# Attention scores in row tiles, four units at a time, with every engine's order in the attention chunks rewritten

## What was changed

A batch's scores are 16 matmuls of 32 rows, each in its own row tile of TensorE, and a unit is now a row tile: the heads whose number leaves the same remainder by four, in one of four banks. The mask goes into each bank in a matmul of its own ahead of them. The keys are kept plain (kT) and no block-diagonal copy is made or zeroed. Eight turned units are kept instead of six. Values 1 to 3 of a chunk go into the output bank, of which there is one instead of two. Projections 2 and 3 and weighing 3 of a chunk are issued in the next chunk. The loops over the unit number are replaced by written-out orders on TensorE, ScalarE, VectorE and GpSimd; the last chunk has one of its own.

```diff
-    KEEP = HP + 2
+    KEEP = 2 * HP
...
-        nmx = sb("nmx", [P, DEEP, HP], F32)
+        nmx = sb("nmx", [P, HP, KC], F32)
...
-        keys_b = staging[:, 0:KC * CB * HP * S].rearrange("p (m i j s) -> p m i j s", m=KC, i=CB, j=HP)
+        kT = staging[:, 2 * 3 * 1024 - KC * CT:].rearrange("p (m t) -> p m t", m=KC)
...
-        score_b, turn_b, out_b, misc_b = banks[0:3], banks[3:5], banks[5:7], banks[7]
+        score_b, turn_b, out_b, misc_b = banks[0:4], banks[4:6], banks[6], banks[7]
...
-            nc.gpsimd.memset(staging[:, 3 * 1024:], 0.0).then_inc(keys_zeroed, 1)
...
             def keep(c, t):
-                m, bank = t // 2, score_b[(NT + t) % DEEP]
+                m, bank = t // 2, score_b[t % HP]
                 if t % 2 == 0:
-                    for j in range(HP):
-                        r = slice(j * HD, (j + 1) * HD)
-                        ins = copy(keys_b[r, m, :, j, :], bank[r, 0:CT].rearrange("p (i s) -> p i s", i=CB))
+                    ins = copy(kT[:, m, :], bank[:, 0:CT])
...
             def keep_values(c, i):
-                copy(v[0:S, i].rearrange("p h d -> p (h d)"), turn_b[i % 2][0:S, :]).then_inc(v_done.sem, 1)
+                copy(v[0:S, i].rearrange("p h d -> p (h d)"), (out_b if i else turn_b[0])[0:S, :]).then_inc(v_done.sem, 1)
...
-                nc.tensor.matmul(score_b[b][0:S, 0:HP * S], eye[0:S, 0:S], mask[0:S].unsqueeze(1).to_broadcast([S, HP, S]),
-                                 start=True, stop=False)
-                nc.tensor.matmul(score_b[b][0:S, 0:HP * S], qT[:, m, i * S:(i + 1) * S],
-                                 keys_b[:, m, i].rearrange("p j s -> p (j s)"), start=False, stop=True).then_inc(s_ready.sem, 1)
+            def mask_scores(c, n):
+                i, r = n // HP, n % HP
+                if i == 0:
+                    pe.wait_ge(kq_done.sem, kq_done.after(c, KC + 1 + r))
+                else:
+                    pe.wait_ge(exp_done.sem, exp_done.after(c, n - HP + 1))
+                nc.tensor.matmul(score_b[r][0:S, 0:KC * S], eye[0:S, 0:S], mask[0:S].unsqueeze(1).to_broadcast([S, KC, S]),
+                                 start=True, stop=False, skip_group_check=True)
+
+            def scores(c, i):
+                t = slice(i * S, (i + 1) * S)
...
+                for m in range(KC):
+                    for r in range(HP):
+                        p = slice(r * HD, (r + 1) * HD)
+                        ins = nc.tensor.matmul(score_b[r][0:S, m * S:(m + 1) * S], qT[p, m, t], kT[p, m, t], start=False,
+                                               stop=m == KC - 1, tile_position=(r * HD, 0), skip_group_check=True)
+                ins.then_inc(s_ready.sem, 1)
...
             def weigh(c, i):
                 pe.wait_ge(pT_copied.sem, pT_copied.after(c, HP * (i + 1)))
-                pe.wait_ge(x1_done.sem, x1_done.after(c, i - 1))
+                if i == 0:
+                    pe.wait_ge(v_done.sem, v_done.after(c, CB))
+                pe.wait_ge(x1_done.sem, x1_done.after(c, i))
...
+            def attend(c, first):
+                mask_scores(c, 1)
+                mask_scores(c, 2)
+                mask_scores(c, 0)
+                mask_scores(c, 3)
+                scores(c, 0)
+                if not first:
+                    project(c - 1, 2)
...
+                turn_chunk(c + 1, 0)
+                turn_probs(c, 0)
+                if not first:
+                    weigh(c - 1, 3)
+                mask_scores(c, 5)
+                mask_scores(c, 4)
+                turn_probs(c, 1)
+                turn_chunk(c + 1, 1)
+                mask_scores(c, 6)
+                mask_scores(c, 7)
+                scores(c, 1)
+                if not first:
+                    project(c - 1, 3)
+                turn_probs(c, 2)
+                turn_probs(c, 3)
...
+                turn_probs(c, 10)
+                mask_scores(c, 15)
+                scores(c, 3)
...
+                keys_or_queries(c + 1, 0)
+                turn_probs(c, 11)
+                turn_probs(c, 12)
...
+                turn_probs(c, 15)
+                keys_or_queries(c + 1, 4)
+                keys_or_queries(c + 1, 5)
+                keys_or_queries(c + 1, 6)
+                keys_or_queries(c + 1, 7)
+                values(c + 1, 0)
```

More of the change, by code:

```diff
@@ L504, in store_scale @@
                                     ).then_inc(tok_scattered.sem, 16)
[L506 to L521, removed]
+            def attend(c, first):
+                normalise_tokens(c + 1, 0)
+                scale_probs(c, 0)
+                scale_probs(c, 1)
+                normalise_tokens(c + 1, 1)
+                scale_probs(c, 2)
+                normalise_tokens(c + 1, 2)
+                normalise_tokens(c + 1, 3)
+                scale_probs(c, 3)
+                scale_probs(c, 4)
+                scale_probs(c, 5)
+                scale_probs(c, 6)
+                scale_probs(c, 7)
+                if not first:
+                    normalise_rows(c - 1, 0)
+                    normalise_rows(c - 1, 1)
+                    normalise_rows(c - 1, 2)
+                    normalise_rows(c - 1, 3)
+                scale_probs(c, 8)
+                scale_probs(c, 9)
+                scale_probs(c, 10)
+                scale_probs(c, 11)
+                scale_probs(c, 12)
+                scale_probs(c, 13)
+                scale_probs(c, 14)
+                scale_probs(c, 15)
                 if not first:
@@ L666, in exp_logits @@
                 nc.scalar.activation(ex_t[:], whole.logits, ACT.Exp, scale=-1.0).then_inc(ex_t_done.sem, 1)
[L668 to L698, removed]
@@ new lines, in exponentials @@
+            def exponentials(c, n):
+                act.wait_ge(max_done.sem, max_done.after(c, n + 1))
+                act.wait_ge(probs.sem, probs.after(c, n - 2 + 1))
+                for h in range(KC):
+                    ins = nc.scalar.activation(pr[0:S, n % 2, h, :], score_b[n % HP][0:S, h * S:(h + 1) * S], ACT.Exp,
+                                               bias=nmx[0:S, n % HP, h:h + 1],
+                                               accum_out=tot[0:S, n % HP, h:h + 1])
+                ins.then_inc(exp_done.sem, 1)
@@ new lines, in attend @@
+            def attend(c, first):
+                exponentials(c, 0)
+                exponentials(c, 1)
+                split_token(c + 1, 0)
+                exponentials(c, 2)
+                exponentials(c, 3)
+                if not first:
+                    split_output(c - 1, 3)
+                split_token(c + 1, 1)
+                exponentials(c, 4)
+                exponentials(c, 5)
+                exponentials(c, 6)
+                keep_values(c, 1)
+                exponentials(c, 7)
+                keep_values(c, 2)
+                split_token(c + 1, 2)
+                keep_values(c, 3)
+                split_output(c, 0)
+                exponentials(c, 8)
+                split_token(c + 1, 3)
+                exponentials(c, 9)
+                exponentials(c, 10)
+                split_context(c + 1)
+                exponentials(c, 11)
+                split_output(c, 1)
+                if not first:
+                    keep_normed(c - 1, 0)
+                    keep_normed(c - 1, 1)
+                exponentials(c, 12)
+                exponentials(c, 13)
+                if not first:
+                    keep_normed(c - 1, 2)
+                exponentials(c, 14)
+                if not first:
+                    keep_normed(c - 1, 3)
+                exponentials(c, 15)
+                keep(c + 1, 0)
+                if not first:
+                    exp_logits(c - 1)
+                keep(c + 1, 1)
+                keep(c + 1, 2)
+                split_output(c, 2)
+                keep(c + 1, 3)
+                keep(c + 1, 4)
+                keep(c + 1, 5)
+                keep(c + 1, 6)
+                keep(c + 1, 7)
+                keep_values(c + 1, 0)
@@ L928, in settled, with choose_all @@
                 step(c, part, k)
-            def spare(c, k):
-                if k < CHOOSE_STEPS:
+            def choose_all(c):
+                for k in range(CHOOSE_STEPS):
                     settled(choose, c, whole, k)
[L935 to L941, removed]
-                    norm_step(norm2, part, last_parts[0].batches)
@@ L944, in attend, with place_all, first_rows_norm @@
-            def attend(c, first, last):
-                if not last:
-                    for i in range(CB):
-                        stats(c + 1, i)
-                    for part in range(NORM_STEPS):
-                        norm_step(norm1, part)
-                    dve.sem_inc(ln1_ready.sem, 1)
+            def place_all(c):
+                for k in range(PLACE_STEPS):
+                    settled(place, c, whole, k)
+            def first_rows_norm(c, quarter):
+                if quarter == 0:
+                    chain.settle()
```

(241 more changed lines are left out.)

359 lines of the change are left out of this document (204 added, 155 removed).

## The computation

```python
x = x + tanh(g_xattn[0]) * xattn(layernorm(x), ctx, Wq, Wkv, Wout)
x = x + tanh(g_ffn[0]) * ffn(layernorm(x), router_w, gate_w, up_w, down_w)

def xattn(q, latent, Wq, Wkv, Wout):          # b=16, sq=100, sk=361
    qp = q @ Wq.T
    k, v = split(latent @ Wkv.T)              # 16 heads of 32 each
    scores = einsum('bhqd,bhkd->bhqk', qh, kh) / sqrt(32)
    attn = softmax(where(tril, scores, finfo.min))   # so only 100 of 361 keys count
    return (attn @ vh) @ Wout.T

def ffn(x, router_w, gate_w, up_w, down_w):   # 8 experts, 512 -> 1024 -> 512
    route = sigmoid(x @ router_w); e = argmax(route)
    return (silu(x @ gate_w[e]) * (x @ up_w[e])) @ down_w[e] * max(route)
```

## Where the time went without the edit

| | |
|---|---|
| median of 3 runs | 557.0 us |
| profiled execution, its own time | 552.4 us |
| its span | 550.6 us |
| mean granted TensorE clock | 0.968 |
| TensorE busy | 500.4 us (91%) |
| VectorE busy | 349.9 us (64%) |
| ScalarE busy | 303.0 us (55%) |
| GpSimd busy | 186.6 us (34%) |

### Profiler output for the unedited kernel

The page is one execution under the profiler, slowest core; times in us unless marked ns, Lnnn a source line. Parts: engine busy times, 40 slices in busy tenths (PEclk is TensorE's granted clock), DMA queues, the critical chain, the costliest instruction groups (busy, mean ns, idle before and its releaser), DMA issues.

```text
span 550.6 us, 11536 instructions
## 1 busy us (share of the span) xinstructions
PE 500.4 (91%) x3787; PEld 421.5 (77%) x3787; DVE 349.9 (64%) x745; ACT 303.0 (55%) x855; POOL 186.6 (34%) x212
## 2 busy tenths in 40 slices
PE   0999999999999999966689999999999999999991
PEld 0976686678666866645589999999999999999980
DVE  3678567756885566887265666757666665766731
ACT  0799658874796579422154455454554554545530
POOL 5534304731573047332521322234122331321311
PEclk9999999999999999995599999999999999999997
DMA  8500032103311031082457667778667698677610
GB/s 199 176 2 2 17 91 89 61 18 91 90 44 30 15 91 61 18 294 72 106 148 258 196 207 231 238 217 258 211 208 226 197 288 235 193 227 222 216 45 29
DMA packets 58910, 77.30 MB, mean 140 GB/s; under 512 B 5074, under 2 KB 40506, under 8 KB 58880
## 3 DMA queue, kind: packets, MB, share of 16 engines
q1 hardware_dynamic: 53728, 66.90, 40.3%
q0 software_dynamic: 5152, 10.03, 6.4%
HBM read 67.76 MB, written 10.34 MB: 142 GB/s over the span
## 4 chain that ended last, share of the span: by engine, by line
PE 69%; issue 8%; DVE 7%; ACT 6%; POOL 4%; DMA 3%; DVEq 0%; ACTq 0%; SPq 0%; POOLq 0%
PE bank L1155 20%; PE bank L1157 20%; PE bank L1156 20%; ACT pr L675 3%; POOL pn L513 3%; PE bank L1250 2%; DMA staging<-in_L_xattn_Wq 2%; PE bank L1240 2%; PE bank L1411 1%; PE bank L1259 1%; PE bank L1176 1%; ACT staging L619 1%; DVE pT L977 1%; PE bank L1300 1%; DVE nmx L968 1%
## 5 line engine op out<-in xcount | busy, mean ns | idle before, releaser
L1155 PE MATMUL bank<-x_hi,gu_hi 128*128 128x224 f32 x512 | 143.1, 280 | 2.7 <-ACT qT L751 1.4
L1156 PE MATMUL bank<-x_lo,gu_hi 128*128 128x224 f32 x512 | 141.0, 275 | 0.0
L1157 PE MATMUL bank<-x_hi,gu_lo 128*128 128x224 f32 x512 | 140.8, 275 | 0.0
L1155 PEld LDWEIGHTS bank<-x_hi,gu_hi 128*128 128x128 f32 x512 | 99.1, 194 | 4.5 <-DVE x_lo L788 1.6
L1156 PEld LDWEIGHTS bank<-x_lo,gu_hi 128*128 128x128 f32 x512 | 99.2, 194 | 1.0
L1157 PEld LDWEIGHTS bank<-x_hi,gu_lo 128*128 128x128 f32 x512 | 99.2, 194 | 0.0
L675 ACT ACTIVATE pr<-bank,nmx 100x100 f32<-100x100 f32 x256 | 85.6, 374 | 13.8 <-DVE nmx L968 9.1
L788 DVE TENSOR_TENSOR gu_lo<-staging,gu_hi 128x1024 fp32r<-128x1024 f32 x64 | 76.8, 1221 | 16.2 <-ACT gu_hi L619 15.0
L619 ACT ACTIVATE gu_hi<-staging 128x1024 fp32r<-128x1024 f32 x64 | 66.0, 1052 | 30.0 <-DMA staging<-in_L_ffn_up_w 19.0
L513 POOL TENSOR_TENSOR pn<-pr,inv 100x400 f32<-100x400 f32 x64 | 54.7, 854 | 72.8 <-DVE inv L961 67.7
L675 ACT ACTIVATION_READ_ACCUMULATOR pr<-bank,nmx 100x1 f32 x256 | 60.3, 237 | 0.0
(11 more groups left out here) (184 smaller groups left out, 955.4 us busy)
## 6 DMA issues: line engine op xcount, KB each, us to landing
staging<-in_L_ffn_gate_w SPq DMA_DIRECT2D x32, 512.0 KB, 5.4
staging<-in_L_ffn_up_w SPq DMA_DIRECT2D x32, 512.0 KB, 7.1
staging<-in_L_ffn_down_w SPq DMA_DIRECT2D x32, 512.0 KB, 4.0
x_rows<-x SPq DMA_DIRECT2D x8, 800.0 KB
xt<-in_x SPq DMA_DIRECT2D x4, 800.0 KB
xr<-in_x SPq DMA_DIRECT2D x16, 200.0 KB
staging<-in_L_xattn_Wq SPq DMA_DIRECT2D x1, 1024.0 KB, 10.6
x<-in_L_xattn_Wout SPq DMA_DIRECT2D x1, 1024.0 KB, 9.5
```

The lines of the kernel that those rows point to most:

```text
L1155: nc.tensor.matmul(dst, a[0], b[0], start=first, stop=False)
L1156: nc.tensor.matmul(dst, a[0], b[1], start=False, stop=False)
L1157: return nc.tensor.matmul(dst, a[1], b[0], start=False, stop=last)
```

## Forecast, written ahead of the run

The prediction took TensorE's throughput to bound the attention chunks. Middle chunks falling from 56.4 to about 51 us, and first and last giving 4 to 5 us each, made 19 us in all: 538 us, range 528 to 550.

## Measured

Run time went down by 2.8%.

The changed kernel took 540.44 us, median of 4 runs (537.39 to 543.96), beside 556.5 us for the kernel before; the ratio is 0.9719 with a 95% interval of 0.9656 to 0.9783. It is faster by 16 us.

The account below looks back on a forecast made before the run.

Parts of the forecast that it names:

- The bound: Attention chunks: TensorE's own throughput limits them, busy 54.09 us of a 56.44 us chunk period, with small waits.
- the main term: Scores in attention chunks: overlapping row tiles cut a batch from 2.72 to 0.8 to 1.5 us, 5 to 7.5 us a chunk.
- The two losses: Each batch's start: a fresh softmax chain (maximum 563 ns, scaling 855 ns) and one shared output bank; no total given.
- The moved projections: Start of the next chunk: projections 2 and 3 and the last weighing fill it; their work stays, no size given.
- The last chunk: Last attention chunk: forecast, like the first, to give 4 to 5 us.
- The two middle chunks: Middle attention chunks: each estimated to fall from 56.4 to about 51 us.
- ScalarE's key copies: ScalarE in each chunk: loses 12 of 16 key copies of 497 ns, 6 us a chunk, not all of it arriving.
- The expert stage: Stage after attention and routing: claimed untouched by the change.
- The way to the other side: Attention batches: row tiles do not overlap, TensorE waits 1.5 us more a batch, about 565 us; slower by over 0.5%: 0.06.

## Afterwards

### Why the prediction was right, and where it was not

**The bound and the main term held.** The forecast was that the attention chunks are bound by TensorE's throughput and that four row tiles running together would cut a batch's scores from 2.72 us to 0.8 to 1.5 us. They take 0.89 us. The main cause of the measured 16 us is this overlap: with the same 16 matmuls issued one row tile after the other (2.19 us a batch) the kernel took 560.5 us, ratio 1.0138 to before instead of 0.9719, and with full-width scores in the changed order 561.73 us, ratio 1.0164. TensorE is busy for 6.6 and 6.8 us less in the two middle chunks, and they are 5.4 and 6.8 us shorter. The two losses that the prediction expected there, from the chain behind each batch's scores and from the single output bank, were small: in the first middle chunk TensorE waited 0.26 us for scaled probabilities and 0.68 us for the bank. The Trainium skill, TensorE: Matmul & The Clock Gate, section "Measured speedup vs the span model", has four row tiles of 32 rows and 512 columns at 3.07 times; here, at 100 columns, the trace has 2.72 / 0.89 = 3.1 times against the full-width matmuls of the kernel before, and 2.19 / 0.89 = 2.5 times against the same 16 matmuls issued tile after tile.

**Four banks go with it.** The Trainium skill, TensorEngine Tiling (Array Packing), section "Gotcha 1: PSUM Pressure", says that different row tiles cannot access the same bank at a time. The change gives each row tile its own of four banks; no run here put two into one, so that rule was not tried.

**The moved projections mattered more than forecast.** The prediction said in passing that projections 2 and 3 and the last weighing fill the next chunk's start and that their work stays. With them back in their own chunk the kernel took 564.01 us (ratio 1.0187), and 570.22 us (1.0307) with VectorE's statistics kept early. Scores of four units at once leave TensorE without this work until the first unit has passed its maximum, exponentials and scaling: 4.51 us from the first scores to the first transposes of probabilities, of which the moved projection fills 2.9. Without it TensorE waited 2.4 and 0.6 us there with VectorE early, and 4.04 and 0.2 us with VectorE late; in both, the wait ended first with the next tokens' normalised rows and then with the probabilities. Then the granted clock fell to 0.50, and with VectorE late a middle chunk grew by 8.5 us, half idle time and half slower work. So in these orders the gain takes two things, the overlap that frees TensorE's time and work to put behind each chunk's first scores; with either one taken out, the kernel is 1.4 to 3.1% slower than before. How much of the second is owed to the place alone is not shown, as each of those two runs added a delay of its own (late statistics on VectorE in one, 2.2 us for the low part of the output in the other), and no order made for projections at home was tried.

**The last chunk was the step that failed.** The forecast had the first and last chunk give 4 to 5 us each. The first gave 5.7 us. The last became 2.8 us longer: two projections and a weighing, about 6.4 us of work, came into it, as much as its scores gave back (busy 40.55 to 41.14 us), and idle time rose from 3.3 to 5.5 us spread over waits for the turned probabilities (1.8 us), the low part of the output (1.3) and the exponentials that still read the score banks (1.2). The prediction knew that this work moves one chunk on, but did not add it to the sum of the chunk where it ends up. Taking the work out again did not shorten the last chunk (47.7 us with the projections at home), as idle time rose to 7.9 us and the clock was 0.86; so that the work came in is shown, and what the chunk would take without it in an order of its own is not. The first chunk should for the same reason have given far more than 5.7 us, its scores and the moved 6.4 us; its idle time grew from 1.4 to 4.8 us and its clock fell to 0.50 for some ten microseconds. With those waits filled by matmuls that nobody reads the clock stayed up and the chunk took 45.0 us instead of 46.5.

**The sum came out close partly by luck.** The two middle chunks were forecast to give 5.4 us each and gave 5.4 and 6.8; the first gave about 1 us more than forecast, the last missed by about 7 us, and start, routing and expert stage together added 1.0 us. In the traces that makes 14.1 us where 19 were forecast. By the medians it is 16 us, and 540.44 us is 2.4 us from the 538 forecast; the stated range, 22 us wide, has room for such a miss.

**ScalarE's key copies** were named as a further saving of 6 us a chunk without a price. No price can be measured: with four copies for each again, 5.9 us more of ScalarE in a middle chunk, the chunk took 49.56 us against 49.52, and the kernel's ratio was 0.9719 as well.

**The expert stage** was said to be untouched. Its instructions are; it took 1.9 us longer in the profiled run. Its beginning ran at half clock for 5.7 us where it had been about 4.4, which explains at most a part. The rest is not settled; no run addressed it.

**The way to the other side** was tiles that don't overlap and 1.5 us more waiting in each batch, at about 565 us. That price doesn't follow from its terms: 16 batches of 1.5 us on 557 us make 581. Issued one tile after the other, a batch's scores took 2.19 us, a little less than the 2.72 us of the four full-width ones; the waiting did not come in the middle chunks (idle time 1.2 us a chunk in that run), and the kernel took 560.5 us. The overlap is what decided against this rival.

### What to carry to other kernels

Where TensorE is busy for over 90% of a stretch and works on a block of zeros, row tiles can give the time back (here 5.4 of 6.6 us and 6.8 of 6.8 us a chunk), if neighbouring instructions go to different tiles: the order of two loops was worth 4% of this kernel's time. A step that makes several units ready at once leaves TensorE without that work until the first of them has gone through the other engines; have independent work of that length to issue right behind it (here 2.9 us of projection and 0.5 us of transposes). And when work is moved to the next stage of a pipeline, add it to the last stage's sum, where here it took up all that the scores had given back.

### What had not been expected of the hardware

One row tile's matmuls in turn are not four times as slow as four tiles together: 2.19 us against 0.89 us a batch, 2.5 times, and a little less than the 2.38 us by which four full-width matmuls of 400 columns delayed the next work at the same place, with the order unchanged and the row tiles undone.

The granted clock fell to its lower level (0.50, 1.2 of 2.4 GHz) in the first chunk after one wait of 2.4 us and two of 0.3 and 0.5 us within five microseconds, and came back at about 50 us. With these waits filled by matmuls that nobody reads it did not fall there, but did once in chunk 2, where the same waits (1.1 to 1.2, 0.7, 0.2 and 0.2 us) had left it at 1.00 in the kernel after. Half clock on a stretch full of waits cost 1.5 us, though some ten microseconds ran at half speed.
